# A fused two-layer gated transformer block: context split and loads moved ahead in the last phase

**Profile.** One profiled execution on the slowest core, in us unless ns is written; L12 is line 12 of the kernel. 1 busy time (PEld: TensorE's weight loads), 2 busy tenths in 40 slices (PEclk: granted clock), 3 DMA queues, 4 the chain that ended last, 5 costly groups with the idle time before them and its releaser, 6 DMA issues. The chain is left out here.

```text
span 1737.0 us, 24698 instructions
## 1 busy us (share of the span) xinstructions
PE 1504.8 (87%) x6969; PEld 951.4 (55%) x6969; DVE 1229.2 (71%) x2141; ACT 872.9 (50%) x1434; POOL 926.8 (53%) x1160
## 2 busy tenths in 40 slices
PE   4799999998999999996649999999996578888886
PEld 3556666565656666662214555555552466666665
DVE  3567887878787777766537888888885266666666
ACT  3355655565655655554525555555553344444442
POOL 3257665675657665665643434433431166666664
PEclk9899999999999999996569999999998788888898
DMA  5928466574937466496544444444442534444421
GB/s 184 264 86 248 148 192 209 158 231 137 258 122 233 150 192 179 116 280 154 170 136 97 102 115 109 108 105 116 112 91 64 206 100 129 134 133 133 134 73 58
DMA packets 247020, 259.03 MB, mean 149 GB/s; under 512 B 140028, under 2 KB 156936, under 8 KB 243208
## 3 DMA queue, kind: packets, MB, share of 16 engines
q1 hardware_dynamic: 246920, 257.85, 51.9%
HBM read 149.50 MB, written 76.58 MB: 130 GB/s over the span
## 5 line engine op out<-in xcount | busy, mean ns | idle before, releaser
L660 ACT ACTIVATE a_probs<-a_sc 128x512 f32<-128x512 f32 x512 | 300.2, 595 | 296.5 <-PE a_sc L556 295.4
L745 DVE TENSOR_REDUCE a_negmax<-a_mx 128x1 f32<-128x512 f32 x512 | 337.6, 674 | 95.6 <-PE a_mx L539 94.6
L870 POOL TENSOR_TENSOR a_acc<-a_acc,a_probs 128x512 f32<-128x512 f32 x256 | 330.8, 1323 | 19.7 <-ACT a_probs L660 19.0
L870 POOL TENSOR_TENSOR a_acc<-a_probs 128x512 f32<-128x512 f32 x128 | 166.6, 1320 | 260.9 <-ACT a_probs L660 260.1
L539 PE MATMUL a_mx<-a_stack 96*128 96x512 f32 x512 | 231.4, 452 | 50.8 <-DVE a_negmax L745 39.3
L556 PE MATMUL a_sc<-a_stack 97*128 97x512 f32 x512 | 219.3, 431 | 26.2 <-ACT a_probs L660 19.2
L1020 PE MATMUL bank<-wcode,b_xq 128*128 128x512 bf16 x1024 | 228.2, 381 | 6.6 <-DMA b_xq<-b_xcode 6.6
L539 PEld LDWEIGHTS a_mx<-a_stack 96*128 96x128 f32 x512 | 102.0, 199 | 127.6 <-DVE a_negmax L745 77.9
L1020 PEld LDWEIGHTS bank<-wcode,b_xq 128*128 128x128 bf16 x1024 | 100.4, 98 | 129.5 <-DMA b_xq<-b_xcode 8.0
L751 DVE RECIPROCAL a_attn<-a_den 128x128 f32<-128x128 f32 x128 | 120.9, 948 | 60.2 <-PE a_den L584 60.2
L1396 PE MATMUL last_bank<-c_cn,c_pt 128*128 128x512 f32 x384 | 111.1, 447 | 54.0 <-issue 28.8
(11 more groups left out here) (165 smaller groups left out, 2582.5 us busy)
## 6 DMA issues: line engine op xcount, KB each, us to landing
a_stack<-spill SPq DMA_DIRECT2D x192, 256.0 KB, 4.8
spill<-k_part SPq DMA_DIRECT2D x64, 512.0 KB, 3.5
ctx_t<-k_wo SPq DMA_DIRECT2D x16, 1024.0 KB, 8.4
c_ct<-ctx_t SPq DMA_DIRECT2D x8, 2048.0 KB, 8.0
a_stage<-in_x_dram SPq DMA_DIRECT2D x32, 256.0 KB, 5.0
a_stage<-in_ctx_dram SPq DMA_DIRECT2D x32, 256.0 KB, 2.7
attn_t<-a_attn SPq DMA_DIRECT2D x32, 256.0 KB, 4.3
b_xin<-in_x_dram SPq DMA_DIRECT2D x32, 256.0 KB, 2.7
```

What stands on the lines that cost most here:

```text
L660: nc.scalar.activation(probs[:, k, j, :], sc[i % 2][:], ACT.Exp, scale=SCALE).then_inc(exp_done, 1)
L745: nc.vector.tensor_reduce(negmax[:, g % 2, j, t:t + 1], mx[i % 2][:], axis=AX.X, op=ALU.max, negate=True).then_inc(mx_done, 1)
L870: nc.gpsimd.tensor_tensor(acc[:, j], probs[:, 0, j] if k == 1 else acc[:, j], probs[:, k, j], ALU.add)\
```

**Old kernel.**

| what | before |
|---|---|
| median of 3 runs | 1736.27 us (1735.21 to 1736.81) |
| profiled execution, its own time | 1738.76 us |
| its span | 1737.0 us |
| PE busy | 1504.8 us (87%) |
| DVE busy | 1229.2 us (71%) |
| ACT busy | 872.9 us (50%) |
| POOL busy | 926.8 us (53%) |

**Task.**

```python
x = x + tanh(g_xattn[0]) * mha(layernorm(x), ctx, ctx, ...)        # phase one: 16 heads
x = x + tanh(g_ffn[0]) * bitlinear_ffn(layernorm(x), ...)          # phase two
# the last phase, the one that is changed:
x = x + tanh(g_xattn[1]) * attention(layernorm(x), ctx)
x = x + tanh(g_ffn[1]) * mxfp4_linear(layernorm(x), weight, bias, delta_w, delta_act)
# attention(h, v) = softmax(h @ v.T) @ v, one head, D = 512
# mxfp4_linear: x and weight rounded to 4-bit floats by blocks of 32, then x_q @ w_q.T + bias
# x, ctx: (8, 512, 512) float32
```

**Change tried.** The places of `cload`, `csplit`, `ctload` on the clock move earlier (the split of a batch's last tile from place 130 to place 0 of its batch, where its first `pv` has place 132), `xload` moves later, and `craw` has four buffers. At the start of the phase the first batch's x tiles, norms and context come first, the context in four transfers with a semaphore each. The weight `w1raw` and the bias are loaded behind them, and the weight is turned a quarter at a time behind the scores of the first four tiles, in the bank of `ffn`.

```diff
--- before.py
+++ after.py
@@ -1221,7 +1221,6 @@
         held = sem("held")
         w1_loaded, w1_turned, w1_hi, w1_lo, bf_loaded, bf_done = (sem(n) for n in ("w1_loaded", "w1_turned", "w1_hi", "w1_lo",
                                                                                    "bf_loaded", "bf_done"))
-        w1_banks = [banks[3], banks[6], banks[7], banks[5]]
 
         def blocks(ap):
             return ap.rearrange("p (b n) -> p b n", n=BL)
@@ -1229,11 +1228,11 @@
         def spread(ap):
             return ap.unsqueeze(2).broadcast_to([P, NBL, BL])
 
-        XR, R2 = 8, 2
+        XR, CR, R2 = 8, 4, 2
         w1 = sb("w1", [P, C, 2, D], F32R)
         bf = sb("bf", [P, D], F32)
         w1raw = sb("w1raw", [P, C, D], F32)
-        craw = sb("craw", [P, R2, D], F32)
+        craw = sb("craw", [P, CR, D], F32)
         ct = sb("ct", [P, PAIR, C, 2, S], F32R)
         cn = sb("cn", [P, PAIR, T, 2, D], F32R)
         xr = sb("xr", [P, XR, D], F32)
@@ -1261,10 +1260,11 @@
         bank_s, bank_pv, bank_f = banks[4:6], banks[6], banks[7]
 
         x_loaded = [sem(f"x_loaded{i}") for i in range(XR)]
-        c_loaded = [sem(f"c_loaded{i}") for i in range(R2)]
+        c_loaded = [sem(f"c_loaded{i}") for i in range(CR)]
         stored = [sem(f"stored{i}") for i in range(R2)]
         cn_hi, cn_lo = sem("cn_hi"), sem("cn_lo")
         ct_loaded = [sem(f"ct_loaded{i}") for i in range(PAIR)]
+        ct_first = [sem(f"ct_first{c}") for c in range(C)]
         n_loaded = [sem(f"n_loaded{i}") for i in range(PAIR)]
         xn_done = sem("xn_done")
         ln_stats, ln_mv, ln_eps, ln_rstd, ln_done = (sem(f"ln_{n}") for n in ("stats", "mv", "eps", "rstd", "done"))
@@ -1278,7 +1278,7 @@
         y_turned, yt_done, f_full, out_done = [sem(f"y_turned{i}") for i in range(R2)], sem("yt_done"), sem("f_full"), sem("out_done")
 
         W = 100
-        at = dict(cload=-240, cload_step=99, csplit=-170, csplit_step=100, ctload=-250, xload=-300, norm=-70, xturn=-31,
+        at = dict(cload=-400, cload_step=99, csplit=-300, csplit_step=100, ctload=-420, xload=-190, norm=-70, xturn=-31,
                   score=0, recip=58, pturn=74, pv=132, ln2=175, norm2=206, scale=(216, 236, 238, 240), mag=288, quant=(300, 305, 310),
                   yturn=336, ycopy=470, ffn=479, store=502, max=34, exp=44, x3=35, out=23, act_turn=6, act_split=20, pool_split=30,
                   dve_turn=13, pool_scale=4, pool_quant=8, pool_ln=0)
@@ -1314,16 +1314,21 @@
         with nc.Block() as block:
             @block.sync
             def _(sp):
+                def load_x(b, t):
+                    sp.dma_start(xr[:, t % XR, :], x[bass.ds(b, 1), t % T * P:(t % T + 1) * P, :]).then_inc(x_loaded[t % XR], 16)
+
                 def window(it, shift, name, args):
                     t = args[0]
                     b = (it + shift) * PAIR + t // T
                     rows = slice(t % T * P, (t % T + 1) * P)
                     if name == "cload":
-                        sync_wait(sp, held, cn_hi, it, shift, TT, t - 1)
-                        sync_wait(sp, held, cn_lo, it, shift, TT, t - 1)
-                        sp.dma_start(craw[:, t % R2, :], ctx_in[bass.ds(b, 1), rows, :]).then_inc(c_loaded[t % R2], 16)
+                        sync_wait(sp, held, cn_hi, it, shift, TT, t - CR + 1)
+                        sync_wait(sp, held, cn_lo, it, shift, TT, t - CR + 1)
+                        sp.dma_start(craw[:, t % CR, :], ctx_in[bass.ds(b, 1), rows, :]).then_inc(c_loaded[t % CR], 16)
                     elif name == "ctload":
                         h = t // T
+                        if isinstance(it, int) and it + shift == 0 and t == 0:
+                            return
                         sync_wait(sp, held, s_full, it, shift, TT, t + T - TT)
                         sp.dma_start(ct[:, h].rearrange("p c h s -> p (c h s)").bitcast(F32), ctx_t[bass.ds(b, 1)].rearrange("o p n -> (o p) n"))\
                             .then_inc(ct_loaded[h], 16)
@@ -1332,8 +1337,13 @@
                             sp.dma_start(norm1[:, h].rearrange("p t n -> p (t n)"), ln_in[bass.ds(b, 1)].rearrange("o p n -> (o p) n"))\
                                 .then_inc(n_loaded[h], 16)
                     elif name == "xload":
-                        sync_wait(sp, held, out_done, it, shift, TT, t - XR + 1)
-                        sp.dma_start(xr[:, t % XR, :], x[bass.ds(b, 1), rows, :]).then_inc(x_loaded[t % XR], 16)
+                        first = isinstance(it, int) and it + shift == 0
+                        if not first or t >= T:
+                            sync_wait(sp, held, out_done, it, shift, TT, t - XR + 1)
+                            load_x(b, t)
+                        if first and t == 0:
+                            sp.dma_start(w1raw[:], w1_code).then_inc(w1_loaded, 16)
+                            sp.dma_start(bf[:], bias_in.partition_broadcast(P)).then_inc(bf_loaded, 16)
                     elif name == "yturn":
                         sync_wait(sp, held, y_done, it, shift, TT, t + 1)
                         sync_wait(sp, held, yt_done, it, shift, TT, t - 1)
@@ -1341,8 +1351,14 @@
                     elif name == "store":
                         sync_wait(sp, held, out_done, it, shift, TT, t + 1)
                         sp.dma_start(x_out[bass.ds(b, 1), rows, :], xo[:, t % R2, :]).then_inc(stored[t % R2], 16)
-                sp.dma_start(w1raw[:], w1_code).then_inc(w1_loaded, 16)
-                sp.dma_start(bf[:], bias_in.partition_broadcast(P)).then_inc(bf_loaded, 16)
+                load_x(0, 0)
+                with nc.allow_non_contiguous_dma(reason="two numbers a token, once a batch"):
+                    sp.dma_start(norm1[:, 0].rearrange("p t n -> p (t n)"), ln_in[0]).then_inc(n_loaded[0], 16)
+                for c in range(C):
+                    sp.dma_start(ct[:, 0, c].rearrange("p h s -> p (h s)").bitcast(F32), ctx_t[0].rearrange("p (c n) -> p c n", c=C)[:, c])\
+                        .then_inc(ct_first[c], 16)
+                for t in range(1, T):
+                    load_x(0, t)
                 ck.run(sp, window)
                 for s in stored:
                     sp.wait_ge(s, NB * T // R2 * 16)
@@ -1355,10 +1371,13 @@
                         last = nc.tensor.transpose(turns.bank(name, t)[:, c * P:(c + 1) * P], src[:, c * P:(c + 1) * P], ident[:])
                     last.then_inc(signal, 1)
 
-                pe.wait_ge(w1_loaded, 16)
-                for o in range(C):
+                def turn_w1(o):
+
+                    pe.wait_ge(w1_loaded, 16)
+                    if o:
+                        pe.wait_ge(w1_lo, o)
                     for c in range(C):
-                        last = nc.tensor.transpose(w1_banks[o][:, c * P:(c + 1) * P], w1raw[:, o, c * P:(c + 1) * P], ident[:])
+                        last = nc.tensor.transpose(bank_f[:, c * P:(c + 1) * P], w1raw[:, o, c * P:(c + 1) * P], ident[:])
                     last.then_inc(w1_turned, 1)
 
                 def window(it, shift, name, args):
@@ -1371,19 +1390,23 @@
                         wait_count(pe, exp_done, it, shift, TT, t + 1)
                         turn(name, it, t, probs[:, t % R2, :], p_turned)
                     elif name == "score":
-                        if isinstance(it, int) and it + shift == 0 and t == 0:
-                            pe.wait_ge(w1_hi, C)
-                            pe.wait_ge(w1_lo, C)
+                        first = isinstance(it, int) and it + shift == 0
                         wait_count(pe, x_lo, it, shift, TT, t + 1)
                         wait_count(pe, x_hi, it, shift, TT, t + 1)
-                        if k == 0:
+                        if k == 0 and h == 0 and not first:
+                            wait_count(pe, ct_loaded[h], it, shift, 1, 0, 16)
+                        if k == 0 and h:
                             wait_count(pe, ct_loaded[h], it, shift, 1, 1, 16)
                         wait_count(pe, exp_done, it, shift, TT, t - 1)
                         for c in range(C):
+                            if first and t == 0:
+                                pe.wait_ge(ct_first[c], 16)
                             for n, (a, m) in enumerate(PASSES):
                                 last = nc.tensor.matmul(bank_s[t % 2][:], xt[:, t % R2, c, a, :], ct[:, h, c, m, :],
                                                         start=c == 0 and n == 0, stop=c == C - 1 and n == 2)
                         last.then_inc(s_full, 1)
+                        if first and t < C:
+                            turn_w1(t)
                     elif name == "pv":
                         wait_count(pe, p_hi, it, shift, TT, t + 1)
                         wait_count(pe, p_lo, it, shift, TT, t + 1)
@@ -1397,6 +1420,9 @@
                                                         start=c == 0 and n == 0, stop=c == T - 1 and n == 2)
                         last.then_inc(pv_full, 1)
```

(39 more changed lines are left out.)

**Effect.** New time over old: 0.9588, so faster.

| what | before | after |
|---|---|---|
| median | 1736.54 us (1735.21 to 1736.83, 4 runs) | 1664.28 us (1663.19 to 1667.24, 4 runs) |
| ratio to before | | 0.9588, 95% interval 0.9571 to 0.9605 |
| profiled execution, its span | 1738.76 us, 1737.0 us | 1667.24 us, 1665.5 us |
| first transfer of the last phase, us of the span | 1346.91 | 1347.51 |

A forecast was written before the change was run, and what follows sets the result against it. TensorE was taken to bound the kernel once its wait at each batch's first `pv` goes: 68.5 us from 28 tiles, about 1.8 at the last batch, some 3 at the start, less about 2: 71 us less, 1665 us, range 1656 to 1682.

The forecast's parts named there:

- the slow groups: First `pv` of a batch, after 7.21 us idle: matmuls at a lower clock take 4.18 to 4.67 us instead of 2.89.
- That the wait goes: First `pv` of each batch: split placed 132 units ahead, over a tile earlier, so the wait goes in all eight batches.
- That no other engine would bind: Middle of a batch: GpSimd's round without the 1.29 us split falls from 8.93 to about 7.6 us, under TensorE's 8.36.
- The milder miss: Inside a tile: GpSimd or the chain through the norm stays at 9.1 us a tile, giving 1682 us; no separate chance.
- The size of a tile: First `pv` to the last batch's: 8.5 us a tile, 28 tiles in 238 us instead of 306.5, so 68.5 us go.
- The rival with the lower clock throughout: TensorE, busy without gaps, gets the lower clock throughout: batch near 67 us, whole about 1897 us; slower had chance 0.02.
- The start of the phase: Phase's first `pv`: some 3 us earlier, against about 2 us back for ScalarE's first norm and the weight's quarter turns.
- The 3 us: Start of the phase: the first `pv` starts some 3 us earlier because its own wait is gone.
- the 2 us: Start of the phase: ScalarE's first norm behind context loads and four quarter turns between tiles cost about 2 us.

**Why the prediction was right in its sum and wrong at the start of the phase.**

The forecast was 1665 us with 1656 to 1682; the kernel takes 1664.28 us.

**The main cause.** Before, TensorE stood idle 7.1 to 7.2 us ahead of the first `pv` of seven of the eight batches (3.55 us in the first one), until GpSimd had split the batch's fourth context tile, and then worked at the lower clock. A window of the kernel before over one such group shows it, with the window that follows:

```profile
1509.26:1515.00 5.74, 5.74 (x15) 4.47 (x16) 0.18 (x1) 0.00 (x0) 0.00 (x0) 0.50 0.59 241
1515.00:1520.00 5.00, 5.00 (x27) 4.16 (x25) 4.74 (x9) 3.03 (x5) 1.56 (x4) 1.00 0.02 3
```

After 7.1 us without a matmul the granted clock is 0.50, the 1.2 GHz level, for these 5.7 us, and 1.00, the 2.4 GHz level, in the next window. The Trainium skill ("TensorE: Matmul & The Clock Gate", What's actually happening) describes these two states and that the lower one is what an idle engine falls back to; by that rule, the trace agrees. The first `pv` took 5.46 us there instead of 2.89, and a batch 44.0 us. With the wait gone a batch is 33.6 us; the idle time and the slow group are about 9.7 of these 10.4 us, and the 28 tiles between the phase's first `pv` and that of the last batch went from 306.5 to 235.6 us: 70.9 of the 71.5 us by which the spans differ. The forecast had read the slow groups as 4.18 to 4.67 us; the row with 4.18 holds 9 of the 12 matmuls, and whole groups took 5.41 to 5.46 us at six of the eight batches. Its sum does not use that reading.

**That the wait goes: right, and for two reasons together.** The change gives the split over a tile of lead, and it puts it in another place of GpSimd's order inside a tile. With the split over a tile ahead but still between the x update and the layer norm, the kernel took 1680.4 us, and a tile 9.13 us in the steady part. With the split behind the code write but hardly ahead of its `pv` (the kernel before, all context splits moved by 30 units), it took 1686.5 us, most tiles 8.4 us, and 2.41 to 2.50 us of idle time were left at each batch boundary. Only both bring 1664 us. The new start of the phase and the four buffers, with the old places, took 1743.2 us.

**That no other engine would bind: right.** The forecast took from GpSimd's 8.93 us a round with the 1.29 us split inside that a round without it would take 7.6 us and fit under TensorE's 8.36 us. With the split back in that place the round from norm to norm, through VectorE and GpSimd, is 9.13 us and binds; with it behind the code write TensorE is busy 33.56 of 33.67 us of a batch. The 7.6 us itself no run shows, since TensorE sets the pace there. The milder miss that was feared, 9.1 us a tile and 1682 us, is just what the kernel with the old place shows (1680.4 us).

**The size of a tile: slightly off.** Forecast 8.5 us, measured 8.41 (235.58 / 28). That gave 2.4 us more gain than reckoned. The rival with the lower clock throughout did not come: over the 28 tiles the granted clock is 1.00.

**The start of the phase: wrong.** The forecast had the first `pv` 3 us sooner, as its own wait goes, less 2 us for ScalarE's first norm, which stands behind context loads, and for the quarter turns of the weight. It came 0.8 us later, counted from the phase's first transfer. The 3 us were there: with the new places but the old start (weight first, turned before the first tile) the first `pv` came 28.21 us after the first transfer instead of 32.06, 3.85 us sooner. The step that failed is the 2 us: the new start costs 6.3 us. With the old start the kernel took 1658.0 us, 6.3 us less than with the whole change. Of these, 4.65 us lie ahead of the first `pv` (28.21 against 32.86) and 1.5 in the 28 tiles behind it.

Some 2.8 of the 6.3 us are the quarter turns: with them and the old order of loads the phase, from its first transfer to the end of the span, takes 314.5 us instead of 311.7 (medians 1661.9 and 1658.0 us; 318.0 and 1664.3 us with the whole change). Before the change the weight was turned while TensorE waited for x anyway; now TensorE, ScalarE and VectorE do it inside the first four tiles, and the next `pv` groups follow by 8.77, 8.80 and 8.49 us instead of 8.30. The other 3.5 us come with the order of loads. Loading x first did not bring the first score forward (18.8 us after the first transfer, 18.2 with the old start), because ScalarE's order puts three context splits ahead of the first norm, and those wait for context tiles that are issued after x and the transposed context. With the norm ahead of them (1660.6 us in all) the score starts at 6.8 us, and TensorE then waits 5.33 us for the weight, which the new order loads behind all this.

Most of these 3.5 us is TensorE's clock. Against the kernel with the quarter turns and the old loads the first score starts 0.75 us later, takes 0.95 us more (5.49 us at a granted clock of 0.50, 4.54 us at 0.64), and the second score takes 1.53 us more (4.56 us at 0.63, 3.03 us at 1.00). The first score differs as much between runs with the same old start (4.38 to 5.46 us), so the loads need not be the cause of its 0.95 us. The second score took 4.56 to 4.62 us in all four runs with the new order of loads and 2.99 to 3.03 us in all four with the old one. Why is open: the idle time just ahead of it is the same 1.55 us in the two kernels compared.

So the sum came out as close as it did by some luck, because two small misses had opposite signs: 2.4 us too little gain for the tiles, and 1.8 us too much at the start. In the profiled executions the earlier phases also ended 0.6 us later.

**What to carry to other kernels.**

When an engine feeds a wait once in several tiles, look both at how early its step is due and at what stands ahead of it in its in-order queue: in a slot where that engine waits for another anyway the step cost TensorE nothing, while the same lead in the old slot cost 16 us. A wait on the busiest engine is dearer than its length where its clock falls with it (7.1 us of idle time before each batch's first `pv`, and a batch 10.4 us longer). Loading the first tile's data first helps only if nothing in the in-order queue of its consumer waits for data that are loaded later; time such a start by itself, since here it hid a loss of 6 us behind a gain of 72.

**What the runs showed of the hardware that I had not expected.**

A GpSimd instruction on one element a partition takes 0.18 to 0.20 us in one place and 0.65 in another, and a VectorE instruction 0.68 or 1.26 us. Rows of the kernel with the split over a tile ahead but in its old place:

```profile
1468.84 1.30 POOL L1586 TENSOR_TENSOR c_cn<-c_craw,c_cn 128x512 fp32r<-128x512 f32 x1
1469.43 1.26 DVE L1540 SCALAR_TENSOR_TENSOR c_y<-c_mag,c_y 128x512 f32<-128x512 bf16 x1
1470.09 0.65 POOL L1592 TENSOR_TENSOR c_veps<-c_mv,k_eps 128x1 f32<-128x1 f32 x1
```

VectorE's `c_y` (L1540, both inputs in SBUF) starts at 1469.43 while GpSimd's split runs, and takes 1.26 us; GpSimd's `c_veps` starts at 1470.09 and takes 0.65 us, until VectorE's instruction is over. Means from 1450 to 1550 us (busy us, mean ns of one), kernel after and then the kernel with the old place:

```profile
L1595 POOL TENSOR_TENSOR c_rstd<-c_veps,k_mhalf 128x1 f32<-128x1 f32 x12 | 11.9, 993 | 0.9
L1528 DVE TENSOR_SCALAR c_blk<-c_blk 128x16 f32<-128x16 f32 x12 | 10.1, 839 | 0.0
...
L1540 DVE SCALAR_TENSOR_TENSOR c_y<-c_mag,c_y 128x512 f32<-128x512 bf16 x12 | 8.2, 682 | 0.0
...
L1592 POOL TENSOR_TENSOR c_veps<-c_mv,k_eps 128x1 f32<-128x1 f32 x12 | 2.3, 190 | 0.0
```

```profile
L1540 DVE SCALAR_TENSOR_TENSOR c_y<-c_mag,c_y 128x512 f32<-128x512 bf16 x11 | 13.9, 1262 | 0.0
...
L1592 POOL TENSOR_TENSOR c_veps<-c_mv,k_eps 128x1 f32<-128x1 f32 x11 | 7.0, 641 | 0.0
...
L1595 POOL TENSOR_TENSOR c_rstd<-c_veps,k_mhalf 128x1 f32<-128x1 f32 x11 | 6.0, 548 | 0.9
...
L1528 DVE TENSOR_SCALAR c_blk<-c_blk 128x16 f32<-128x16 f32 x11 | 1.8, 165 | 0.0
```

The two engines hold each other up when such instructions overlap. The Trainium skill ("GPSIMD Engine Reference", Specifications) says that GpSimd shares its SBUF interfaces with VectorE and that they contend when VectorE's instruction is in a 2-port performance mode or has two SBUF inputs; by that rule, the trace agrees for L1540. The new place is not free of it: there GpSimd's split meets VectorE's `c_blk` (L1528, one input, and no row shows its mode), which takes 839 ns instead of 165, and GpSimd's `c_rstd` takes 993 ns instead of 548. GpSimd's four short instructions of the layer norm come to 1.95 us a tile in the kernel after and 2.16 us with the old place. With the old place two of the delays lie on the round that binds: 0.45 us at `c_veps` (641 ns against 190) and 0.48 us at `c_nmean` (667 against 185). No run took the overlap away alone, so its share of the 16 us is open.

The clock also fell where TensorE had stood idle for much less. With the context splits of the kernel before moved by 30 units, the idle time ahead of the seven later batches was 2.41 to 2.50 us. The group behind it took 4.41 to 4.58 us at six of them instead of 2.89 (a granted clock of 0.66 for the one of 4.41 us), and 3.01 us at a clock of 1.00 at the seventh, after the same 2.41 us: the length of that idle time does not decide it alone.
